# Second message-passing layer on one core: the order of VectorE's product terms, and the engine that stages edge columns

### What is the reference?

```python
s, v = node_feats[:, :32], node_feats[:, 32:].reshape(-1, 32, 3)
xs = s @ W_up0 / 32 ** 0.5
xv = einsum('nmc,mk->nkc', v, W_up1) / 32 ** 0.5
ss, vv = xs[senders], xv[senders]              # the gather
w = mlp(radial_embedding(edge_length)).reshape(-1, 4, 32)
m0 = w[:, 0] * ss
m1 = w[:, 1][:, :, None] * ss[:, :, None] * Y1[:, None, :]
m2 = w[:, 2][:, :, None] * vv
m3 = w[:, 3] * (einsum('emc,ec->em', vv, Y1) / 3 ** 0.5)
msg_s = segment_sum(concat([m0, m3]), receivers)
msg_v = segment_sum(concat([m1, m2]), receivers)
```

### What was edited?

Three products that read `w` from PSUM come first: `w01s`, the first 32 columns of `m`, and the upper half of `mc`. Only then come `vdot`, which reads SBUF alone, the lower half of `mc`, the two sums of `vdot`'s components one right behind the other, and the last product. The two copies of `stage1` go from VectorE to ScalarE, where they stand ahead of the two Silu operations of the edge network, with a wait for the terms of the step that had the ring slots.

```diff
+                def stage(j, s):
+                    hold(act)
+                    act.wait_ge(F["mids_ok"], steps(j, s - GSLOT))
+                    q = s % RING
+                    tiles = bass.DynSlice(j * RING + s, TPS, step=STEPS)
+                    C(st_edge[:, q, :, :], edge[:, tiles, :])
+                    C(gidx[:, q, :], edge[:, tiles, 0]).then_inc(F["staged"], 1)
+                act.wait_ge(windows_ok, 1)
+                act.wait_ge(unit_ok, PASSES + LEAD)
+                for s in range(GSLOT):
+                    stage(0, s)
...
+                        stage(j, q + GSLOT)
                         mlp(F, j, q + 3)
...
                 dve.wait_ge(got[k][q % GSLOT], j * (16 * TPS * RING // GSLOT) + 16 * TPS * (q // GSLOT + 1))
-                V.tensor_tensor(vdot[:, :, :, :], gv, unit, ALU.mult).then_inc(own, 1)
                 dve.wait_ge(S["w_mm"], steps(j, q + 1))
                 V.tensor_tensor(w01s, w[:, :, MUL:2 * MUL], g[:, :, 0:MUL], ALU.mult).then_inc(own, 1)
-                dve.wait_ge(own, done + 1)
-                V.tensor_tensor(vsum[:, :, 0, :], vdot[:, :, 0, :], vdot[:, :, 1, :], ALU.add).then_inc(own, 1)
                 V.tensor_tensor(m[:, :, 0:MUL], w[:, :, 0:MUL], g[:, :, 0:MUL], ALU.mult)
                 V.tensor_tensor(mc[:, :, :, MUL:], w[:, :, 2 * MUL:3 * MUL].unsqueeze(2).to_broadcast([P, TPS, 3, MUL]), gv, ALU.mult)
+                V.tensor_tensor(vdot[:, :, :, :], gv, unit, ALU.mult).then_inc(own, 1)
+                dve.wait_ge(own, done + 1)
+                V.tensor_tensor(mc[:, :, :, 0:MUL], w01s.unsqueeze(2).to_broadcast([P, TPS, 3, MUL]), unit, ALU.mult)
+                dve.wait_ge(own, done + 2)
+                V.tensor_tensor(vsum[:, :, 0, :], vdot[:, :, 0, :], vdot[:, :, 1, :], ALU.add).then_inc(own, 1)
                 dve.wait_ge(own, done + 3)
                 V.tensor_tensor(vsum[:, :, 1, :], vsum[:, :, 0, :], vdot[:, :, 2, :], ALU.add).then_inc(own, 1)
-                dve.wait_ge(own, done + 2)
-                V.tensor_tensor(mc[:, :, :, 0:MUL], w01s.unsqueeze(2).to_broadcast([P, TPS, 3, MUL]), unit, ALU.mult)
                 dve.wait_ge(own, done + 4)
                 V.tensor_tensor(m[:, :, MUL:2 * MUL], w[:, :, 3 * MUL:], vsum[:, :, 1, :], ALU.mult).then_inc(S["mids_ok"], 1)
...
-                for s in range(GSLOT):
-                    stage1("f1", 0, s)
...
-                        stage1("f1", j, q + GSLOT)
```

### What did one profiled run look like?

One profiled execution on the slowest core, in us unless ns is written; L12 is line 12 of the kernel. 1 busy time (PEld: TensorE's weight loads), 2 busy tenths in 40 slices (PEclk: granted clock), 3 DMA queues, 4 the chain that ended last, 5 costly groups with the idle time before them and its releaser, 6 DMA issues.

```text
span 4509.5 us, 84014 instructions
## 1 busy us (share of the span) xinstructions
PE 3289.8 (73%) x19408; PEld 2197.7 (49%) x19408; DVE 2992.7 (66%) x10877; ACT 1676.8 (37%) x3795; POOL 3147.0 (70%) x3186
## 2 busy tenths in 40 slices
PE   7976556666666776667686877777777777777777
PEld 6944345555555555555583434333344434434345
DVE  8976667777677777777774665665655656666563
ACT  1332125555555555555432322222222222222222
POOL 5067777777777777777606677777777777777773
PEclk6587568888887877788898999999999999999999
DMA  8365556666666555555576121121212112121213
GB/s 284 124 209 192 165 177 234 208 229 218 227 214 223 186 185 191 184 186 184 195 240 102 54 57 57 56 57 56 58 56 57 57 56 58 56 58 56 57 56 110
DMA packets 329791, 612.18 MB, mean 136 GB/s; under 512 B 77970, under 2 KB 185922, under 8 KB 329730
## 3 DMA queue, kind: packets, MB, share of 16 engines
q1 hardware_dynamic: 229010, 399.22, 27.2%
q0 software_dynamic: 100720, 212.29, 15.0%
HBM read 393.13 MB, written 218.09 MB: 136 GB/s over the span
## 4 chain that ended last, share of the span: by engine, by line
POOL 30%; issue 23%; DMA 15%; PE 11%; DVE 8%; ACT 3%; SPq 2%; DVEq 1%; POOLq 0%; ACTq 0%
POOL gmem L641 24%; DMA slots<-msg,sidx 12%; PE bank L1724 6%; POOL slots L741 6%; PE bank L1734 3%; DMA gmem<-xtab,gidx 2%; SPq L475 2%; ACT gmem L924 2%; ACT msg L941 1%; DVE same L1313 1%; DVE same L1308 1%; DVE rk L1319 1%; PE bank L1900 1%; DVE msg L1360 1%; PE bank L1712 0%
## 5 line engine op out<-in xcount | busy, mean ns | idle before, releaser
L641 POOL DMA_INDIRECT gmem<-xtab,gidx x1568 | 1559.5, 995 | 636.9 <-issue 610.9
L741 POOL DMA_INDIRECT slots<-msg,sidx x1564 | 1521.3, 973 | 567.5 <-issue 436.7
L1274 DVE TENSOR_TENSOR coef_mem<-gmem,st_edge 128x384 f32<-128x384 f32 x392 | 226.9, 579 | 787.1 <-DMA gmem<-xtab,gidx 787.1
L1724 PE MATMUL bank<-arena,gmem 128*128 128x128 f32 x4000 | 638.4, 320 | 26.3 <-DVE gmem L1433 22.0
L1724 PEld LDWEIGHTS bank<-arena,gmem 128*128 128x128 f32 x4000 | 572.8, 226 | 39.6 <-issue 12.9
L924 ACT ACTIVATE gmem<-iota,arena 128x128 f32<-128x128 f32 x1560 | 485.4, 391 | 283.0 <-DMA arena<-slots 283.0
L1734 PE MATMUL bank<-coef_mem 128*128 128x128 f32 x3136 | 521.7, 321 | 63.8 <-DMA coef_mem<-ytab 53.5
L1359 DVE TENSOR_REDUCE dupd<-rk 128x4 f32<-128x200 f32 x393 | 201.6, 513 | 527.6 <-DMA slots<-msg,sidx 513.0
L1734 PEld LDWEIGHTS bank<-coef_mem 128*128 128x128 f32 x3136 | 484.3, 234 | 99.3 <-issue 91.5
L1849 PE MATMUL bank<-coef_mem 128*32 128x256 f32 x3136 | 514.0, 408 | 0.0
L1835 PEld LDWEIGHTS bank<-w_m,coef_mem 128*128 128x128 f32 x3152 | 422.4, 205 | 163.0 <-ACT coef_mem L1001 156.7
(11 more groups left out here) (214 smaller groups left out, 5341.6 us busy)
## 6 DMA issues: line engine op xcount, KB each, us to landing
arena<-slots SPq DMA_DIRECT2D x250, 544.0 KB, 4.9
arena<-tyb SPq DMA_DIRECT2D x99, 512.0 KB
arena<-dlb SPq DMA_DIRECT2D x99, 512.0 KB
slots<-zero SPq DMA_DIRECT2D x30, 1360.0 KB
coef_mem<-ytab SPq DMA_DIRECT2D x392, 64.0 KB
gmem<-xtab,gidx POOLq DMA_INDIRECT x1568
slots<-msg,sidx POOLq DMA_INDIRECT x1564
slots<-zero SPq DMA_DIRECT2D x1, 13328.0 KB, 41.3
```

The costliest lines, as they stand in the source:

```text
L641: pool.indirect_dma_start(gat[:, s % slots, i, :], None, tab, IX(ap=gidx[:, s % RING, i:i + 1], axis=0)).then_inc(got[k][s % slots], 16)
L741: pool.indirect_dma_start(slots, IX(ap=sidx[:, q % TPS, i:i + 1], axis=0), msg_out[:, q % TPS, i, :], None).then_inc(sent[q % TPS], 16)
L1274: V.tensor_tensor(vdot[:, :, :, :], gv, unit, ALU.mult).then_inc(own, 1)
L1724: last = T.matmul(bank[4 + k % 2][:, k // 2 * P:(k // 2 + 1) * P], node_hot[:, g % 4, i, :], mbuf[:, k, j, 0:P], start=(j == 0), stop=(j = ...
```

### What were the times without the change?

| | |
|---|---|
| time, median of 3 runs | 4478.02 us (4476.79 to 4481.9) |
| the profiled execution's own time | 4511.39 us |
| its span | 4509.5 us |
| busy in 3000 to 3600 us (second layer): TensorE, VectorE, ScalarE, GpSimd | 462.19, 360.21, 170.21, 459.55 us |
| VectorE's idle time in that stretch before L1274, released by the gather | 235.6 us |
| mean length of one in that stretch: L1274; L1276; L1278; L1279; L1280 | 578; 281; 279; 281; 546 ns |
| the same: L1282; L1284; L1286; L1519; copies L1259; L1260 | 280; 550; 283; 281; 177; 170 ns |

### Did it help?

The kernel now needs 1.1% more time.

The changed kernel takes 4525.64 us (median of 4 runs, 4521.71 to 4531.95) against 4478.46 us (4476.79 to 4481.9) before it: a ratio of 1.0114, 95% interval 1.0101 to 1.0128. It is slower by 47 us.

What follows compares the result with a forecast made beforehand. GpSimd's gathers were taken to bound the second layer; fewer collisions with SBUF-only VectorE operations would cut the step from 5.19 to about 5.05 us, 55 us over 392 steps: 4423, stated as 4428 us for scatter, range 4393 to 4482.

Steps and rivals of the forecast that it cites:

- What bounds the layer: Second layer: GpSimd paces it with four gathers per 5.19 us step and an issue gap of about 0.30 us between them.
- The collision: Second layer: gathers wait for SBUF-only VectorE operations to end; excess 0.21 us a step, at most 83 us over 392 steps.
- about 0.12 us after its start: Gather instructions: the moment when one needs something shared and waits until a running SBUF-only VectorE operation ends.
- The third asks at about 1.36 us: Third gather after the change: asks near the end of the moved L1274 (0.87 to 1.43), about 0.07 us of waiting.
- the half of the change that the prediction set aside as freeing nothing: Staging copies, 0.35 us moved from VectorE to ScalarE: claimed to free nothing that sets the end.
- 5.05 was predicted: Second-layer step after the change: falls from 5.19 to about 5.05 us, 0.14 x 392 = 55 us less.
- The way to a slowdown: Third gather asks slightly later, waits out L1284 (0.55 us): 0.19 us a step more, 75 us, 4553 us; slower 0.15.
- The size of the gain: Whole kernel: 55 us less gives 4423 us; alignment scatters, so 4428 us was said.
- The excess of 0.21 us a step: Four gathers of a second-layer step: 4 x 53 ns = 0.21 us, at most 83 us over 392 steps.

### Why was the prediction wrong?

The gathers of a step are counted as the first to the fourth; the products of a step run while the second and third gathers of the next step do. The moved product is `vdot`.

- **Main cause.** The changed kernel is slower (4526 against 4478 us) because the first VectorE product of a step starts 0.22 us after its rows have landed, where it was 0.02 us before (medians; the landing itself stayed at 2.51 us after the fourth gather's start). That puts the moved product, which reads both operands from SBUF, under the third gather instruction of most steps. The third gather grew from 0.952 to 1.171 us in the mean, and 84% of them are longer than 1.05 us. Two runs show both halves. With nothing changed but that a small extra copy on VectorE takes the other waits ahead of the first product, this product started 0.02 us after the landing again, and the kernel took 4471 us instead of 4520 us, level with the 4477 us of the kernel before on the same chip. With the moved product's unit vectors in PSUM, and the 0.22 us kept, the third gather took 0.945 us and the kernel 4437 us, where the kernel before took 4502 us.
- **What bounds the layer** was right: GpSimd's gathers, four to a step, with a gap of 0.305 us that nothing changed. In the profiles of all eight runs the span less the gathers' busy time stayed within 2942 to 2953 us.
- **The collision** was right in the main: a gather that begins more than about 0.05 us after the start of a VectorE operation with both inputs in SBUF waits for that operation's end. Delayed gathers end 0.82 us after that end, 0.12 us less than the 0.944 us that a free one takes; that is the prediction's "about 0.12 us after its start". The second gather did come free, from 1.075 to 0.945 us, and the fourth went from 1.007 to 0.947 us. The Trainium skill, "SBUF — State Buffer", section "SBUF: two separate sides", says that VectorE and GpSimd share one pair of SBUF ports as an exclusive lock, and that a VectorE operation with two SBUF inputs holds it against a GpSimd operation that reads SBUF. The trace agrees for this direction: gathers that came inside the moved product took 1.189 us in the mean with both its inputs in SBUF (336 gathers that began over 0.05 us after it, with over 0.05 us of it left 0.124 us after their own start) and 0.945 us with one of them in PSUM (294 gathers). In the other direction no such hold is seen: where the gather came first, the product took at most 0.07 us longer, far less than a gather's length.
- **The step that failed** was "The third asks at about 1.36 us" after the first product, near the end of the moved product. It asked at 1.15 us, in the middle of the moved product (0.87 to 1.42 us), and waited 0.22 us instead of the 0.07 us predicted. The 1.36 came from the old distance of 2.5 us between the fourth gather and the first product. In the changed kernel this was 2.73 us.
- **Where the 0.2 us came from** is the half of the change that the prediction set aside as freeing nothing, the staging. The copies on VectorE had stood between the earlier waits of a step and the wait for the gather, and had taken those waits with them. Without them five waits collect ahead of the first product. The trace shows them on three instructions, the gather's on the first of them, and about 0.095 us from the start of one to the next. With either half of the change alone the kernel was faster. The new order alone started the first product 0.02 us after the landing and took 4448 us against 4502 us, 55 us less. This is the gain that the prediction had added up, in a step of 5.048 us where 5.05 was predicted, but on a chip where the kernel before was slower than the 4478 us it started from. The staging on ScalarE alone started it 0.12 us after the landing and took 4476 us against 4502 us, 27 us less. Together they cost 43 to 47 us.
- **The way to a slowdown** was named with the wrong sign. The prediction feared a third gather that asks later and waits out the product after the moved one. It came earlier, relative to VectorE, and waited out the moved one.
- **The size of the gain** was also read from the wrong execution. The excess of 0.21 us a step, what its four gathers take above four times 0.944 us, is that of a profiled execution of 4511 us, and was taken off a median of 4478 us. In the profiles of all eight runs the span less all that the gathers took above 0.944 us is 4423 to 4433 us. Of the timed runs' 4478 us, which are 2 us longer than their span, some 43 to 53 us can then have been lost to collisions, 0.11 to 0.14 us a step over 392 steps, an estimate, and 4428 us asked for all or nearly all of it. The same holds for the loss. Between the two profiled executions (4511 and 4523 us) the third gather lost 0.22 us a step and the second and fourth gained 0.19, which leaves 11 us over the layer. The rest of the 47 us is that the timed runs of the kernel before had lost less to collisions than its profiled execution. Why they had is not shown, since no profile of a faster execution of that kernel was kept.

### What carries over to other kernels?

When an engine at its limit loses time only through collisions, the time depends on where operations of another engine fall to a tenth of a microsecond; moving an operation helps only if the start of the whole sequence stays where it was, so price what stands between the landing and the first operation as well as the operations. Before taking an instruction away, see which waits it carries: they move to the next instruction, and the wait that is met last should be the last one, directly on the operation. A collision is better removed than stepped around: with one operand in PSUM the product could fall anywhere, and that was the fastest of the kernels tried. And subtract a gain read in a profile from the time of that same execution, not from a median 33 us away.

### What did the runs show of the hardware?

- Which of the two goes first is settled by their starts. In the kernel before, 191 gathers began within 0.04 us of the start of the SBUF-only first product, before or after it, and took 0.946 us, none over 0.952 us. The 104 that began 0.06 to 0.43 us after it took 1.285 us in the mean, all of them longer than a free one. The product gives way a little: where it had begun up to 0.04 us ahead of such a gather it took 0.61 instead of 0.56 us.
- A delayed gather ended 0.82 us after the end of the product that it met, in the kernel before and in the changed one alike. With one of the product's inputs in PSUM gathers that began inside it took 0.945 us in the mean.
- An instruction of VectorE's sequencer that only waits (49 ns long) cost about 0.095 us from its start to the next one's, even when its semaphores had long been reached. With none, one and two of them behind the gather's wait, the first product started 0.02, 0.12 and 0.22 us after the landing.
- The same gathers' 4 KB packets took 218 to 250 ns on average in different profiles: 218 to 221 ns in the four of the chip where the kernel before took 4502 us, 241 ns in the two of a chip where it took 4477 us. In the two profiles compared above they took 221 ns (before) and 250 ns (after), and it is not known whether these come from one chip. What decides between the lengths was not settled.
